# Constant matrix products on TensorE at the start, and one product pair moved forward

### Which function is being tuned?

```python
x = x + _L0_ffn_ref(_L0_cond_ref(x, id0, W1, b1, W2, b2, gamma, beta), w1, conv_w, conv_b, w2)
x = x + _L1_ffn_ref(_L1_cond_ref(x, id1, down_w, ..., ln_b), router_weight, ..., w_down)

# _L0_cond_ref: adapter, then layer norm
h = relu(einsum('bsh,bha->bsa', x, W1[id]) + b1[id])
a = x + einsum('bsa,bah->bsh', h, W2[id]) + b2[id]
return (a - mean(a)) * rsqrt(var(a) + 1e-5) * gamma[id] + beta[id]

# _L0_ffn_ref: 256 -> 1024 -> 256; bit_linear multiplies rounded rows by weights in {-1, 0, 1}
def act_quant(x):
    scale = 127.0 / clip(max(abs(x), axis=-1, keepdims=True), 1e-05)
    return clip(round(x * scale), -128, 127) / scale
def weight_quant(w):
    scale = 1.0 / clip(mean(abs(w)), 1e-05)
    return clip(round(w * scale), -1, 1) / scale
h = silu(depthwise_conv1d(bit_linear(x, w1), conv_w, conv_b))   # three taps along the sequence
return bit_linear(h, w2)

# _L1_cond_ref: the same kind of adapter with a layer norm
# _L1_ffn_ref: 16 experts, each token sent to 4 of them
out = sum over e of combine[:, e] * (silu(xf @ w_gate[e].T) * (xf @ w_up[e].T) @ w_down[e].T)
```

### What was edited?

Before its first wait for loads, TensorE multiplies a 128 x 128 matrix of ones in bfloat16 28 times by 512 columns of ones, into a bank that nothing reads. GpSimd writes that matrix first, and it has a semaphore of its own. TensorE's third product pair of sequence 0 stands ahead of sequence 1's quantised rows and their scales. ScalarE rounds the second weights after the centre tap of pair 0, where it did so after sequence 1's scales, and VectorE takes these weights' mean right after their sum.

```diff
-        N_CONST = 7 + GROUPS - 1
+        N_CONST = 6 + GROUPS - 1
...
+            pool.memset(ones_b[:], 1.0).then_inc(s_ones, 1)
             pool.memset(ones[:], 1.0).then_inc(s_const, 1)
             pool.memset(gb[0][:], 0.0).then_inc(s_const, 1)
             pool.memset(gb[1][:], 0.0).then_inc(s_const, 1)
             pool.memset(hT[:], 1.0).then_inc(s_const, 1)
-            pool.memset(ones_b[:], 1.0).then_inc(s_const, 1)
...
         def _(pe):
+            def keep_clock(bank, count):
+                for _ in range(count):
+                    pe.matmul(bank, ones_b[:], ones_b[:].rearrange("p (a n) -> p a n", a=1).to_broadcast([P, 4, P]),
+                              start=True, stop=True)
+
+            pe.wait_ge(s_ones, 1)
+            keep_clock(p_tok[:, 1536:2048], 28)
             pe.wait_ge(s_const, N_CONST)
             pe.wait_ge(s_ident, 2)
...
             up_pair(0, 0)
             up_pair(0, 1)
+            up_pair(0, 2)
             adapter0_quant(1)
             token_scales(1)
-            up_pair(0, 2)
             adapter0_hidden(2)
...
             conv_centre(0, 0)
+            weight_round(1, w2f)
             conv_centre(0, 1)
             silu(0, 0)
             adapter0_round(1)
             adapter0_integers(1)
             token_scales(1)
-            weight_round(1, w2f)
...
             weight_sum(1, w2f)
+            weight_mean(1)
             dequant_pair(0, 0)
             adapter0_norm(1)
             dequant_pair(0, 1)
             conv_sides(0, 0)
-            weight_mean(1)
             conv_sides(0, 1)
             dequant_pair(0, 2)
```

More of the change, by code:

```diff
@@ L216, in build @@
         PE_SUMS = (NB - 3, NB - 2, NB - 1)
-        s_const = sem("s_const"); s_ident = sem("s_ident"); s_iota = sem("s_iota")
+        s_const = sem("s_const"); s_ones = sem("s_ones"); s_ident = sem("s_ident"); s_iota = sem("s_iota")
         s_w1 = sem("s_w1"); s_w2 = sem("s_w2"); s_small = sem("s_small"); s_conv_w = sem("s_conv_w"); s_ew = sem("s_ew")
```

### Where does the old version spend its time?

One profiled execution on the slowest core, in us unless ns is written; L12 is line 12 of the kernel. 1 busy time (PEld: TensorE's weight loads), 2 busy tenths in 40 slices (PEclk: granted clock), 3 DMA queues, 4 the chain that ended last, 5 costly groups with the idle time before them and its releaser, 6 DMA issues.

```text
span 375.9 us, 7220 instructions
## 1 busy us (share of the span) xinstructions
PE 312.4 (83%) x1793; PEld 244.8 (65%) x1793; DVE 275.8 (73%) x913; ACT 202.6 (54%) x403; POOL 179.9 (48%) x224
## 2 busy tenths in 40 slices
PE   0772979899999787997584768999999999999995
PEld 0441657686868566785464456878888888888742
DVE  0387699999999999989965845783455556555696
ACT  1245777858787854899244337655543434443301
POOL 3420000121313014778477627777777777776630
PEclk9999999999999895898798659999999999999999
DMA  7604538554765302536162275797975554689696
GB/s 250 173 24 121 120 68 246 140 181 116 225 145 197 39 0 54 131 91 134 43 145 103 79 190 164 217 214 209 282 228 161 156 159 138 189 239 361 208 373 234
DMA packets 56119, 61.52 MB, mean 164 GB/s; under 512 B 10754, under 2 KB 51213, under 8 KB 56080
## 3 DMA queue, kind: packets, MB, share of 16 engines
q1 hardware_dynamic: 46400, 40.78, 41.6%
q0 software_dynamic: 6864, 16.86, 12.7%
q10 hardware_dynamic: 2816, 3.42, 2.8%
HBM read 39.85 MB, written 23.15 MB: 168 GB/s over the span
## 4 chain that ended last, share of the span: by engine, by line
PE 42%; DVE 41%; issue 6%; POOL 3%; DMA 3%; ACT 2%; SPq 1%; DVEq 0%; POOLq 0%; ACTq 0%
PE p_tok L789 18%; PE p_tok L811 9%; DVE cb L1159 5%; DVE q L1173 5%; PE p_pair L780 5%; DVE gb L1148 4%; DVE cb L1164 4%; POOL sent L513 2%; DVE ya L1111 2%; DVE ya L1107 2%; DMA w2b<-in_l_w2b 2%; DVE bn_a L1099 1%; DVE q L1133 1%; DVE bn_c L1099 1%; DVE yk L1107 1%
## 5 line engine op out<-in xcount | busy, mean ns | idle before, releaser
L789 PE MATMUL p_tok<-gate_up,x1T 128*128 x316 | 82.4, 384 | 0.1
L513 POOL DMA_INDIRECT sent<-rows,dest x64 | 64.1, 1001 | 28.0 <-issue 17.7
L1381 DVE SCALAR_TENSOR_TENSOR ya<-zk,act,p_tok 128x128 f32<-128x128 f32 x79 | 27.4, 347 | 50.6 <-ACT zk L989 49.8
L789 PEld LDWEIGHTS p_tok<-gate_up,x1T 128*128 128x128 f32 x316 | 54.5, 192 | 4.9 <-issue 0.7
L867 ACT ACTIVATE x1T<-p_pair 128x256 f32<-128x256 f32 x79 | 30.2, 383 | 33.2 <-PE p_pair L780 32.6
L811 PE MATMUL p_tok<-down,za 128*128 x158 | 48.0, 387 | 0.1
L989 ACT ACTIVATE zk<-p_tok 128x128 f32<-128x128 f32 x79 | 21.9, 278 | 35.6 <-PE p_tok L789 35.6
L546 POOL DMA_INDIRECT done<-zb,home x31 | 31.1, 1004 | 10.9 <-issue 4.9
L780 PE MATMUL p_pair<-ident,act 128*128 128x128 f32 x158 | 30.7, 278 | 3.9 <-DMA act<-sent 3.9
L780 PEld LDWEIGHTS p_pair<-ident,act 128*128 128x128 f32 x158 | 22.4, 144 | 12.2 <-issue 4.6
L886 ACT ACTIVATE cb<-gb,convs 128x256 f32<-128x256 f32 x48 | 26.1, 593 | 5.5 <-DVE gb L1148 5.1
(11 more groups left out here) (245 smaller groups left out, 735.1 us busy)
## 6 DMA issues: line engine op xcount, KB each, us to landing
act<-sent SPq DMA_DIRECT2D x79, 129.0 KB, 2.8
gate_up<-in_gate_upT SPq DMA_DIRECT2D x4, 1024.0 KB, 6.9
rows<-done SPq DMA_DIRECT2D x8, 512.0 KB, 7.4
sent<-pad SPq DMA_DIRECT2D x17, 129.0 KB, 5.9
ga<-in_l_gamma SPq DMA_DIRECT2D x16, 128.0 KB, 4.8
be<-in_l_beta SPq DMA_DIRECT2D x16, 128.0 KB, 5.4
down<-in_downT SPq DMA_DIRECT2D x4, 512.0 KB, 8.0
xTb<-in_xT SPq DMA_DIRECT2D x7, 256.0 KB, 3.2
```

The lines of the kernel that those rows point to most:

```text
L513: pool.indirect_dma_start(out=sent[:, :], in_=rows[:, t % RT, c, :], in_offset=None, out_offset=bass.IndirectOffsetOnAxis(ap=dest[:, t, c: ...
L789: ins = pe.matmul(p_tok[:, n % 2 * 512:n % 2 * 512 + 2 * HI], xTe[n % 2][:, k, :], gate_up[:, bass.ds(e, 1), k, :], start=k == 0, stop=k = ...
L1381: dve.scalar_tensor_tensor(he[n % 2], sg[n % 2], xr[n % XR][:, D + 1:D + 2], p_tok[:, n % 2 * 512 + HI:n % 2 * 512 + 2 * HI], ALU.mult, AL ...
```

### How long did it take before?

| What | Value |
| --- | --- |
| Time, median of 3 runs (lowest to highest) | 377.08 us (376.34 to 377.3) |
| The profiled execution's own time, and its span | 377.74 us, 375.9 us |
| Busy TensorE matmul, VectorE, ScalarE, GpSimd | 312.4, 275.8, 202.6, 179.9 us |
| TensorE busy from 0 to 11.8 us | 0.00 us |
| TensorE and VectorE busy from 11.8 to 30 us | 15.53 and 9.38 us |
| TensorE and VectorE busy from 30 to 42 us | 4.00 and 7.71 us |
| TensorE and VectorE busy from 42 to 60 us | 15.17 and 16.99 us |

### What was predicted before the run?

The prediction saw the gain in the pipeline fill, where TensorE and VectorE wait for each other in turn. Savings of 2.9, 0.6, 1.3 and 0.9 us sum to 5.7, less 0.7 for falls: 372.0 us, range 369.5 to 375.6.

### Did it help?

New time over old: 0.9954, so close to no change.

The change makes the kernel faster, by much less than was forecast: 375.44 us (median of 22 runs) against 376.94 us (22 runs of the kernel before), a ratio of 0.9954 with a 95% interval of 0.9938 to 0.997. By this ratio that is about 1.7 us (1.5 us between the medians), where 5 us were forecast. The profiled execution took 375.78 us.

A forecast was written before the change was run, and what follows sets the result against it.

The forecast's parts named there:

- That the products end ahead of the load: TensorE's start: the 28 products, a mixture of slow and fast pace, end near 10 us, before the load at 11.83 us.
- That the fast level lasts through the short waits: Pipeline fill: TensorE's clock, once raised by the products of ones, stays at 2.4 GHz through the short waits.
- the first term: Fill, at the fast level: first products to sequence 0's statistics shrink from 6.3 us by about 2.9 us.
- The second and third terms: Fill, at TensorE's fast level: the first product pair shrinks by 0.6 us, and sequence 2's adapter saves another 0.9 us.
- The sum of 5.7 us: Whole fill: the savings from the fast level and the new order together, before 0.7 us is taken off for falls.
- The new order: Fill: moving the third pair removes VectorE's 3.36 us wait, mostly overlapped; with part of ScalarE's rounding, counted as 1.3 us.
- That an earlier start reaches the end: After the fill: VectorE is busy for 50.76 of 52 us, so an earlier start should reach the kernel's end.
- That the time is about 375.7 us if only the order pays: Whole kernel: the forecast's case in which only the new order brings a gain, at about 375.7 us.

### Why was the prediction wrong: the fast level doesn't survive TensorE's long waits?

The kernel became 1.7 us faster (0.9954, 0.9938 to 0.997), where 5 us were forecast. The main cause of the small gain is that TensorE's clock, raised from its lower to its higher level by the 28 products of ones, falls again while the engine waits in the fill of the pipeline. The fill is the first 45 us or so, in which the first three sequences pass their adapters. In the change's trace the products end at 8.80 us, the first load lets TensorE go on at 11.41 us, and the granted clock went from 1.00 to 0.50 between 11.00 and 11.40 us. The first adapter's four products then take 1.94 us, as before, and the statistics of sequence 0, with which VectorE begins its norm, start 6.32 us after that adapter, as before. With products of ones in all three long waits of the fill, these four products took 1.08 us, the fast pace lasted through the fill, sequence 2's statistics started 6.1 us sooner, and the kernel took 372.47 us, a ratio of 0.9897 (0.9866 to 0.9929).

Point by point:

- **That the products end ahead of the load** was right: about 10 us was forecast, 8.80 us measured.
- **That the fast level lasts through the short waits** is the step that failed. Three terms hung on it: 2.9 us up to the first statistics, 0.6 us for the first product pair, 0.9 us for sequence 2's adapter, 4.4 of the 5.7 us in the sum, with only 0.7 us taken off for falls. In the change's trace all three are nought: 1.94 us for the adapter, 2.83 us for twelve products of the pairs (0.24 us each; eight took 1.87 us before), 1.97 us for sequence 2's adapter against 1.05 us at 52.73.
- **The size of the first term** was right where its condition held. With 40 products, which left a wait of 0.81 us, the first statistics came 3.65 us after the first adapter in place of 6.32: 2.7 us sooner. But that kernel took 375.29 us, 0.9947 (0.9927 to 0.9968), hardly less than the change. In its trace the level fell near 25 us, behind a wait of 2.88 us, and the fill was slow again up to about 42 us.
- **The second and third terms** didn't come even there. The second was lost with the level near 25 us, just ahead of the first product pair. For the third, TensorE waits another 6.37 us for sequence 1's rounded rows before it reaches sequence 2's adapter. That wait stood in the trace of before, as 7.34 us, and the prediction didn't weigh it.
- **The sum of 5.7 us** was about right for a fill that stays fast: with products in all three waits sequence 2's statistics came 6.1 us sooner.
- **The new order** was counted as 1.3 us. The change's trace shows 0.83 us (0.97 us with the order alone): sequence 2's adapter no longer stands behind the third pair's 0.85 us, while VectorE's wait of 3.36 us for the third pair became one of 3.91 us for the fourth. With the order alone the kernel took 376.31 us, 0.9982 (0.996 to 1.0004): the right way, and not clear of none by time. ScalarE's rounding of 1.99 us did move into idle time, at 30.46 us.
- **That an earlier start reaches the end** was right: VectorE is as busy as before from 60 to 112 us (50.75 of 52 us). With products in all three waits, sequence 2's statistics came 5.9 us sooner from the start of the span, and the span was 6.5 us shorter (369.4 against 375.9 us), though the timed runs show only 3.9 us.
- **That the time is about 375.7 us if only the order pays** lies near the 375.44 us measured, but partly by luck: the order alone brought 0.7 us, the products alone 1.1 us.

What the products do bring is unsteady. Alone, in the old order, they took the kernel to 375.81 us, 0.9971 (0.9945 to 0.9997). In that trace the same 28 products took 9.11 us in place of 7.82, the wait behind them was 1.56 us, and the level lasted into the first adapter, for 1.3 us won. With 12 products, and a wait of 5.36 us, the ratio was 0.9991 (0.9965 to 1.0017). So their share of the gain seems to go with the level's survival to the first load. In how many of the timed executions of the change it survives isn't shown, since those leave no trace. Their mean granted clocks give a hint: five of the 22 have 0.933 or 0.934, with a median of 374.15 us, and the other 17 have 0.902 to 0.925, with a median of 375.88 us. The traced one has 0.903, and with 12 products none of twelve is above 0.921. The mean covers the whole execution, so this is no proof.

The Trainium skill, in "TensorE: Matmul & The Clock Gate", under "What's actually happening", says that the throttled state is the default and that activity releases it. The traces agree in part: after a wait of 2.61 us without work the clock was back at 0.50, and products of ones alone kept the fast pace through a stretch of 6.21 us. But the adapters' products of the kernel before did not release it, as the last section says.

### What carries over to other kernels?

Products that raise the clock are worth only what real work finds still raised: place them so that they end when the data arrives, and look for the next long wait behind, since that one can take the level away again. Count a gain from the clock wait by wait: here closing the first wait alone brought almost nothing over the change (375.29 against 375.44 us), closing all three made the kernel 3.9 us faster than before, the change itself 1.7 us. The pace shows in the durations of equal products (1.94 against 1.05 us for four); read it in several executions if the waits are near the edge.

### What did the runs show of the hardware that was not expected?

- The same 28 products, started at 0.98 us both times, took 7.82 us in one execution and 9.11 us in another: the moment at which the level rises isn't fixed by the program alone.
- The adapter's products held the fast level when they found it: with 40 products ahead, all of those from 12.31 to 20.2 us were fast, with waits of at most 0.68 us between them. But in the kernel before they did not raise it: TensorE was busy 15.53 of 18.20 us from 11.8 to 30 us, and the durations stayed slow.
- The level can fall behind a wait, while work runs again: with the 28 products alone it fell near 13.7 us (the stretch from 11.40 to 14.00 has 0.94 on average), 2 us after the first adapter had begun at the fast pace.
- Until the first change of level in a trace, the granted-clock column shows 1.00 even where products run at half pace: before the change it says so from 11.8 to 30 us, and the same durations (1.94 us for the adapter) stand beside 0.50 in the trace after it.
